# Three early tiles of batch one normalised by VectorE, their transposed copies moved, and the first factor products put behind the fourth similarity row

**Trace summary.** One profiled execution on the slowest core, in us unless ns is written; L12 is line 12 of the kernel. 1 busy time (PEld: TensorE's weight loads), 2 busy tenths in 40 slices (PEclk: granted clock), 3 DMA queues, 4 the chain that ended last, 5 costly groups with the idle time before them and its releaser, 6 DMA issues.

```text
span 665.9 us, 10601 instructions; the slowest of 8 cores (662.0 to 665.9 us)
## 1 busy us (share of the span) xinstructions
PE 642.7 (97%) x3280; PEld 306.0 (46%) x3280; DVE 333.7 (50%) x673; ACT 382.7 (57%) x550; POOL 188.7 (28%) x170
## 2 busy tenths in 40 slices
PE   1899999999999999999999999999999999999998
PEld 1555544444444444444445544444444444444443
DVE  4776374856944683667265444462270334127031
ACT  4889746761884488168813344578067527815750
POOL 1047994001402210231026666100330150033001
PEclk9999999999999999999999999999999999999999
DMA  7847999135531463166135000000330050034003
GB/s 245 296 57 111 190 220 169 36 107 188 191 127 54 169 191 95 63 181 209 55 116 190 11 1 2 0 1 1 120 134 1 30 191 32 0 101 154 1 8 119
DMA packets 25269, 69.42 MB, mean 104 GB/s; under 512 B 2688, under 2 KB 7808, under 8 KB 25216
## 3 DMA queue, kind: packets, MB, share of 16 engines
q1 hardware_dynamic: 12384, 43.02, 20.1%
q0 software_dynamic: 12688, 25.69, 16.1%
q10 hardware_dynamic: 144, 0.03, 0.0%
HBM read 61.40 MB, written 16.78 MB: 117 GB/s over the span
## 4 chain that ended last, share of the span: by engine, by line
PE 86%; DVE 5%; DMA 4%; issue 3%; ACT 2%; DVEq 0%; ACTq 0%; SPq 0%
PE s L317 17%; PE q L354 17%; PE s L346 16%; PE s L386 13%; PE s L400 13%; PE s L329 4%; DMA stage<-x 4%; PE s L393 3%; PE tb L280 1%; DVE a L507 1%; DVE xntok L606 1%; DVE stage L615 1%; PE q L293 1%; PE tb L338 1%; ACT xT L722 0%
## 5 line engine op out<-in xcount | busy, mean ns | idle before, releaser
L874 ACT ACTIVATE hb<-s,fb1c 128x512 bf16<-128x512 f32 x256 | 172.6, 692 | 98.5 <-PE s L346 98.2
L354 PE MATMUL q<-hb,u2sb 128*128 128x512 bf16 x512 | 148.4, 379 | 0.5 <-ACT hb L874 0.5
L346 PE MATMUL s<-pT,v1sb 128*128 128x512 bf16 x512 | 148.4, 379 | 0.0
L317 PE MATMUL s<-xT 128*128 128x512 bf16 (+3 forms) x640 | 121.5, 350 | 1.2 <-ACT xT L722 0.8
L386 PE MATMUL s<-w2sb,xT 128*128 128x512 bf16 x512 | 117.0, 379 | 0.0
L400 PE MATMUL s<-w2sb,cf 128*128 128x512 bf16 x512 | 117.0, 379 | 0.0
L970 POOL TENSOR_TENSOR stage<-stage,b2b 128x1024 f32<-128x1024 f32 x32 | 75.5, 2362 | 102.5 <-DMA stage<-x 86.5
L979 POOL DMA_DIRECT2D out<-stage x31 | 17.7, 572 | 305.2 <-DVE stage L615 305.2
L317 PEld LDWEIGHTS s<-xT 128*128 128x128 bf16 x640 | 60.0, 99 | 58.6 <-issue 2.0
L907 POOL TENSOR_TENSOR cf<-cf,scaled 128x512 f32<-128x512 f32 (+2 forms) x72 | 79.3, 1119 | 21.6 <-ACT scaled L766 20.6
L615 DVE TENSOR_TENSOR stage<-s,stage 128x512 f32<-128x512 f32 x64 | 41.2, 686 | 74.0 <-PE s L400 74.0
(11 more groups left out here) (74 smaller groups left out, 466.3 us busy)
## 6 DMA issues: line engine op xcount, KB each, us to landing
stage<-x SPq DMA_DIRECT2D x80, 512.0 KB, 5.3
out<-stage POOLq DMA_DIRECT2D x31, 512.0 KB, 3.1
w2sb<-W POOLq DMA_DIRECT2D x8, 512.0 KB, 23.6
v1sb<-V POOLq DMA_DIRECT2D x4, 512.0 KB, 6.0
u2sb<-U POOLq DMA_DIRECT2D x4, 512.0 KB, 13.0
b2b<-b SPq DMA_DIRECT2D x1, 512.0 KB, 10.4
u1sb<-U POOLq DMA_DIRECT2D x1, 512.0 KB, 6.2
v2sb<-V POOLq DMA_DIRECT2D x1, 512.0 KB, 26.6
```

The costliest lines, as they stand in the source:

```text
L317: ins = e.matmul(sbank[bank][:, 0:w], own[:, dc * 512 + s_ * 128:dc * 512 + (s_ + 1) * 128], other[:, dc * 512:dc * 512 + w], start=(dc == ...
L346: ins = e.matmul(sbank[bank][:, :], v1sb[:, rc * 4096 + fc * 128:rc * 4096 + (fc + 1) * 128], pT[t][:, rc * 512:(rc + 1) * 512], start=(rc ...
L354: ins = e.matmul(qbank[rc][:, :], u2sb[:, fc * 256 + rc * 128:fc * 256 + (rc + 1) * 128], hbf[fc % 4][:, :], start=(fc == 0), stop=(fc == 31))
L874: e.activation(out=hbf[fc % 4][:, :], in_=sbank[bank][:, :], func=AFT.Gelu_apprx_tanh, bias=fb1c[:, fc:fc + 1]).then_inc(s_free[bank], 1)
```

**Starting point.**

- time, median of 3: 667.74 us (667.25 to 669.16)
- the profiled execution: 667.4 us; span of its slowest core 665.9 us
- TensorE (PE) busy over the span: 642.7 us, 97%
- ScalarE (ACT) / VectorE (DVE) busy: 382.7 us, 57% / 333.7 us, 50%
- stretch 23 to 32 us: PE / ACT busy: 7.20 of 9 us / 8.01 of 9 us
- stretch 44 to 60 us: PE / ACT busy: 16.00 of 16 us / 14.39 of 16 us
- granted TensorE clock, mean of each core: 1.0

**Computes.**

```python
x = L0_attn_data                      # (16, 2048, 1024) f32
xn = (x - mean) / sqrt(var + eps)     # over the last axis, eps 1e-5
# similarity branch
normed  = xn * rsqrt(max(sum(xn * xn), 1e-12))
sim     = einsum('bnd,bmd->bnm', normed, normed)
counter = softplus(sum(relu(sim), -1, keepdims=True) @ W1 + b1)
a       = concatenate([xn, counter], -1) @ W2
# low-rank feed-forward branch
f       = gelu(xn @ U1 @ V1 + fb1) @ U2 @ V2 + b2
out     = x + a + f
```

**Change tried.** VectorE normalises tiles 1, 3 and 5 of batch 0 as (x - mean) * factor, straight from the moments, and no bias is made for them. For the other tiles it writes -mean into `y2`, and ScalarE makes the bias from it in one operation, not two. ScalarE copies transposed tiles 1, 2 and 3 each at an earlier place in its program. `r_rows(0, 0)`, the first factor products, stand behind row 3 of the similarities on TensorE. VectorE takes the chunks of rows 0 and 1 ahead of the moments of tile 6.

```diff
+ON_V = (1, 3, 5)
...
+    def xn_wait(e, b, i):
+        if b == 0 and i in ON_V:
+            e.wait_ge(xn_vector, ON_V.index(i) + 1)
+        elif b == 0:
+            e.wait_ge(xn_full[0], i + 1 - sum(v < i for v in ON_V))
+        else:
+            e.wait_ge(xn_full[1], i + 1)
...
     # tensor_program, sims
                 if b == 0:
-                    if i in ROW_AT:
+                    if i in ROW_AT[1:]:
                         r_rows(0, ROW_AT.index(i))
                     if i < 15:
                         transposes(0, i + 1)
...
                     ins.then_inc(s_full[bank], 1)
+                if b == 0 and i == ROW_AT[0]:
+                    r_rows(0, 0)
...
     # vector_program
         def scale_square(n):
             j0, j1 = SCALES[n]
-            _, var = moments(0, j0, j1)
+            mean, var = moments(0, j0, j1)
             e.wait_ge(bn_done[0], j1)
-            settle(e.tensor_scalar(out=columns(a2, j0, j1, 0), in0=var, scalar1=1e-5, scalar2=None, op0=ADD))
+            shifted = after(e.tensor_scalar(out=columns(a2, j0, j1, 0), in0=var, scalar1=1e-5, scalar2=None,
+                                            op0=ADD))
+            if j0 not in ON_V:
+                e.tensor_scalar(out=y2[:, j0:j1], in0=mean, scalar1=-1.0, scalar2=None, op0=MUL)
+            e.wait_ge(v_col, shifted)
             e.reciprocal(columns(i2, j0, j1, 0), columns(a2, j0, j1, 0)).then_inc(inv_square, 1)
+
+        def normalise_early(i):
+            e.wait_ge(inv_done, i + 1)
+            if i >= 2:
+                e.wait_ge(tb_full[i % 2], tb_use(0, i - 2))
+            mean, _ = moments(0, i, i + 1)
+            e.tensor_scalar(out=xntok[i % 2][:, :], in0=slots[i], scalar1=mean, scalar2=nr[0][:, i:i + 1],
+                            op0=SUB, op1=MUL).then_inc(xn_vector, 1)
...
                 scale_square(1)
+                normalise_early(1)
...
                 scale_square(3)
+                normalise_early(3)
                 r_squared(0)
...
                 scale_square(5)
+                normalise_early(5)
                 r_squared(1)
+                sim_row(0, 0)
+                sim_row(0, 1)
                 tile_stats(6)
                 scale_square(6)
-                sim_row(0, 0)
-                sim_row(0, 1)
                 sim_row(0, 2)
...
     # scalar_program
         def inv_root(n):
...
             e.activation(out=nr[0][:, j0:j1], in_=i2[:, j0:j1], func=AFT.Sqrt).then_inc(inv_done, 1)
-            e.wait_ge(inv_done, n + 1)
-            e.activation(out=y2[:, j0:j1], in_=nr[0][:, j0:j1], func=AFT.Copy, scale=-1.0).then_inc(inv_minus, 1)
-            e.wait_ge(inv_minus, n + 1)
-            for i in range(j0, j1):
-                ins = e.activation(out=biasn[0][:, i:i + 1], in_=m2[:, i:i + 1, 0], func=AFT.Copy,
-                                   scale=y2[:, i:i + 1])
-            ins.then_inc(stat_done[0], 1)
+            if j0 not in ON_V:
+                e.wait_ge(inv_done, n + 1)
+                for i in range(j0, j1):
+                    ins = e.activation(out=biasn[0][:, i:i + 1], in_=y2[:, i:i + 1], func=AFT.Copy,
+                                       scale=nr[0][:, i:i + 1])
+                ins.then_inc(stat_done[0], 1)
...
         inv_root(0)
         normalise(0)
         inv_root(1)
-        normalise(1)
         transposed(0, 0)
+        transposed(0, 1)
         inv_root(2)
         normalise(2)
-        transposed(0, 1)
         inv_root(3)
-        normalise(3)
+        transposed(0, 2)
+        transposed(0, 3)
         r_root(0)
-        transposed(0, 2)
         inv_root(4)
         normalise(4)
-        transposed(0, 3)
         r_copy(0, 0)
         inv_root(5)
-        normalise(5)
         transposed(0, 4)
         r_root(1)
         inv_root(6)
```

More of the change, by code:

```diff
@@ L168, in build_program @@
     xn_full = [sem(f"xn_full{i}") for i in range(2)]
+    xn_vector = sem("xn_vector")
     tb_full = [sem(f"tb_full{i}") for i in range(2)]
@@ L187, in build_program @@
     p_split = sem("p_split")
-    inv_minus = sem("inv_minus")
     last_stored = sem("last_stored")
@@ L233, in residual @@
             if n < 4:
-                e.wait_ge(xn_full[0], 16)
+                xn_wait(e, 0, 15)
+                e.wait_ge(xn_vector, len(ON_V))
             else:
@@ L240, in sync_program @@
             if i >= 12:
-                e.wait_ge(xn_full[0], i - 12 + 1)
+                xn_wait(e, 0, i - 12)
             tile_in(0, i, i % 12)
@@ L250, in sync_program @@
                 if g == 0 and j < 2:
-                    e.wait_ge(xn_full[0], 13 + j)
+                    xn_wait(e, 0, 12 + j)
                 elif j < 2:
@@ L275, in transposes @@
             src, bank = xntok[i % 2], i % 2
-            e.wait_ge(xn_full[b], i + 1)
+            xn_wait(e, b, i)
             if tb_use(b, i) > 1:
@@ L727, in inv_root @@
             e.wait_ge(inv_square, n + 1)
-            m2 = mv[0][:, :].rearrange("p (i s) -> p i s", s=2)
             e.activation(out=nr[0][:, j0:j1], in_=i2[:, j0:j1], func=AFT.Sqrt).then_inc(inv_done, 1)
-            e.wait_ge(inv_done, n + 1)
-            e.activation(out=y2[:, j0:j1], in_=nr[0][:, j0:j1], func=AFT.Copy, scale=-1.0).then_inc(inv_minus, 1)
-            e.wait_ge(inv_minus, n + 1)
-            for i in range(j0, j1):
-                ins = e.activation(out=biasn[0][:, i:i + 1], in_=m2[:, i:i + 1, 0], func=AFT.Copy,
-                                   scale=y2[:, i:i + 1])
-            ins.then_inc(stat_done[0], 1)
+            if j0 not in ON_V:
[4 more added lines that the diff above has]
+                ins.then_inc(stat_done[0], 1)
         def r_root(m):
@@ L744, in normalise @@
         def normalise(i):
-            e.wait_ge(stat_done[0], next(n for n, (j0, j1) in enumerate(SCALES) if i < j1) + 1)
+            n = next(n for n, (_, j1) in enumerate(SCALES) if i < j1)
+            e.wait_ge(stat_done[0], n + 1 - sum(v < i for v in ON_V))
             if i >= 2:
```

**Outcome.** The kernel needs nearly the same time, 0.48% more.

The changed kernel takes 671.51 us (median of 4 runs) against 667.97 us for the kernel before on the same chip: ratio 1.0048, 95% interval 1.0031 to 1.0066. It is slower by about 0.5%.

What follows compares the result with a forecast made beforehand. Until TensorE fills at about 44 us, a tile-by-tile loop of ScalarE, VectorE and TensorE was taken as the bound. A 4.5 us shift at tile 6, less some tenths regained on ScalarE, gave 672.0 us, range 669.5 to 674.0.

Steps and rivals of the forecast that it cites:

- TensorE has no gap after about 44 us, so a shift of the early rows reaches the end: TensorE over the whole kernel: busy without a break from about 44 us, so only a shift of the first rows counts.
- Tile 3's transposes start as before, and tile 4 is normalised 0.9 us later: Early tiles: tile 3's transposes stay behind row 1, near 20 us; tile 4's normalisation starts near 22.7 us, not 21.78.
- ScalarE idles 3.3 us for the copy: ScalarE ahead of the first factors' copy: it idles some 3.3 us, the copy coming at 27.2 us, not 23.82.
- The series behind it puts tile 6's normalisation 4.5 us later: From that copy through tile 5 and rows 0 and 1: tile 6 normalised from about 33.0 us, not 28.52.
- the term for tile 4: ScalarE copies tile 3 ahead of normalising tile 4, which starts about 0.9 us later and ends at 23.9 us.
- ScalarE gives back only some tenths: ScalarE, full from tile 6 to 42 us, regains only some tenths of a us through the shorter bias chain.
- The way to the other side: If the first factors' copy does not hold up ScalarE, row 5 comes 2.5 us earlier: 665.2 us; faster, chance 0.08.

**Why the prediction was right.**

The forecast was 672.0 us, 4.3 above the kernel before, and 671.51 us was measured, 3.5 above. The main cause is the one forecast: the first factor products stand behind row 3 on TensorE, so their copy comes 2.9 us late (19.59 us after the first moments, 16.72 before) and ScalarE, VectorE and TensorE wait for it in turn. Moving only these products in the kernel before lengthened the slowest of cores 0 to 3 from 666.0 to 670.3 us. Putting only them back in the changed kernel gave 1.0009 times the kernel before (0.9996 to 1.0022). Leaving them where the change puts them, but moving ScalarE's copy of their result behind the root of tile 5, brought the normalisation of tile 5 forward by 3.7 us on core 7 and 4.1 us on core 4, and gave 1.0028 times the kernel before, not 1.0048.

Point by point, with starts counted from the first moments of the core; "projections" is their start, where TensorE is done with the similarity rows of batch 0:

- **TensorE has no gap after about 44 us, so a shift of the early rows reaches the end.** Held. On core 7 the shift was 3.5 us at row 8 and 3.3 at the projections; its span grew by 2.9 us, with its first moments 0.7 us earlier. On core 3 the shift at the projections was 4.4 us and the span grew by 4.9, with the first moments 0.4 us later.
- **Tile 3's transposes start as before, and tile 4 is normalised 0.9 us later.** Both a little off. On core 7 the transposes started 0.7 us earlier (12.32 against 12.98): VectorE had tile 3 ready in time, and they followed row 1 at once. Tile 4 followed 0.5 us later (15.22 against 14.68).
- **ScalarE idles 3.3 us for the copy.** Measured 3.12 us.
- **The series behind it puts tile 6's normalisation 4.5 us later.** The mechanism held and the size was 4.0 us (25.46 against 21.42). The 0.5 us too much stand ahead of the copy, which was forecast 3.4 us late (27.2 against 23.82) and came 2.9 us late, most of it the term for tile 4. From the copy to tile 6's normalisation the forecast had 5.8 us, and 5.9 were measured.
- **ScalarE gives back only some tenths.** Held in kind, with 0.2 us in the forecast's sum and more in the run: on core 7 the shift went from 4.0 us at tile 6 to 3.5 at row 8 and 3.3 at the projections. With the products put back the same shortening took back 0.5 us by row 8 and 0.8 by the projections, of a lag of 0.9.
- **Not in the forecast: TensorE's clock.** On core 3 longer gaps (1.84, 2.02 and 2.33 us ahead of tiles 4, 5 and 6) were followed by stretches with a mean granted clock of 0.56 and 0.59, for the most part the lower of two levels, 1.2 instead of 2.4 GHz. Where that fell in row 5, as on core 3, the row took 4.17 us instead of 2.76, and the shift at row 8 was 4.6 us, not 3.5 as on core 7. With short matmuls put into these three gaps the clock stayed at 1.00 and the slowest of cores 0 to 3 took 669.2 us, still 3.2 above the kernel before. So that the size came out as near as it did is in part luck: a wait over-sized by 0.5 us stood beside a clock loss that was left out.
- **The way to the other side, a lighter ScalarE that brings row 5 forward by 2.5 us, 665.2 us.** It did not come about even with the wait gone: with the products put back, tile 6 was still normalised 0.9 us later than before, since its moments stand behind tile 5's normalisation and two rows on VectorE, and the projections began at 82.4 us against 82.3. ScalarE's load alone did not limit the early rows.

The Trainium skill, "TensorE: Matmul & The Clock Gate", section "What's actually happening", describes the clock as gated between exactly these two levels by TensorE's recent activity. The trace agrees with the levels: stretches of core 7 show 0.50 and 1.00, and the others lie between. The Trainium skill, "VectorE: DVE Perf Modes", section "Mode 2×_2P — use both read ports for one tensor", says that a f32 `tensor_scalar` from SBUF takes two elements a cycle. The trace agrees in kind only: 1,024 elements took 0.81 us there, while one `bn_stats`, another operation, took 0.69 us for 512; no run here measures the rate by itself.

**What to carry to other kernels.**

Before moving a small product on TensorE, look for who copies its result and what stands behind that copy in its engine's fixed program: eight matmuls, 0.61 us together, cost 2.9 us of lateness here, since the next tile's root stood behind their copy. Taking work off an engine is worth only what the loop through the other engines lets through: 7.5 us less on ScalarE brought nothing, not even with the products put back (1.0009 times the time before). When a reordering lengthens gaps ahead of TensorE, count the granted clock too, in the slices where the next rows are on the path.

**What the runs showed that was not expected.**

- The clock fell after gaps of no more than 2.3 us each in the changed kernel (3.1 us in the kernel with only the products moved, where two cores kept full clock through the same gap), and in one execution at different rows on different cores with the same program. The kernel before, whose gaps on core 7 were 0.9 us at most once the clock was up, kept 1.000 on all cores in its profiled execution. In the changed kernel the fall cost nothing in row 4 and about 1.3 us in row 5; with only the products moved it cost 1.2 to 1.5 us in row 4.
- With the moments of tile 6 put back ahead of rows 0 and 1 on VectorE, row 4 waited 1.69 us for its PSUM bank: a consumer moved back by one tile's moments turned a ring of four banks into a wait.
- The kernel with the products put back has the fall of the clock on some cores too, also where the kernel before kept 0.997 or more on the same chip (projections at 82.3 us on cores 5 and 7, at 83.9 on core 4). It is not the whole reason why that kernel, with less work on ScalarE, is not faster, as its cores at full clock began the projections no earlier than the kernel before (82.3 us); what it costs there was not tried by itself.
